# Inverse square roots moved to GpSimd, gelu's half of the product apart, narrower local weights, a new order

## The diff under test

The inverse roots of the norms and of the first layer norm are each made by two GpSimd operations, an add or a maximum and then a power of -0.5; the logarithm, the exponential, the clamp and the Newton steps on ScalarE and VectorE go away. The constants of sign and scale are adapted to it. The product of the gelu half becomes a step of its own (`gg`, three matmuls into two banks), ahead of that of the linear half (`ga`, three matmuls into two banks); gelu waits only for `gg`. ScalarE's tables are loaded where the list of its steps changes from one kind to the other, ahead of the waits of the step that needs them. The transposed weights of the local attention are copied and multiplied over 320 columns where they were 384. The estimated durations, the period (115.2741 to 115.3338) and nearly all planned starts are new, and so are the order on each engine and the use of banks and slots.

```diff
-            def rstd(b):
-                act.activation(xln[:], xmv[:, :, 1], ACT.Ln, bias=bias[:, 0:1]).then_inc(rstd_step, 1)
-                act.wait_ge(rstd_step, b + 1)
-                act.activation(xrs[:], xln[:], ACT.Exp, scale=-0.5).then_inc(end("rstd", b), 1)
...
-            def rnorm(b, l):
-                act.wait_ge(*done("clamp", b, l))
...
-                act.activation(lnn[:, l], ssc[:, l], ACT.Ln, scale=SS_SCALE).then_inc(rn_step, 1)
-                act.wait_ge(rn_step, i + 1)
-                act.activation(rn[:, l], lnn[:, l], ACT.Exp, scale=-0.5, bias=bias[:, 1:2]).then_inc(end("rnorm", b, l), 1)
...
-            def clamp(b, l):
-                dve.tensor_scalar(ssc[:, l], ss[:, l], 1e-24, None, ALU.max).then_inc(end("clamp", b, l), 1)
-            def rnorm_step(b, l):
-                dve.tensor_tensor(r2[:, l], rn[:, l], rn[:, l], ALU.mult).then_inc(newton_step, 1)
-                dve.tensor_tensor(r2[:, l], r2[:, l], ssc[:, l], ALU.mult).then_inc(newton_step, 1)
-                dve.scalar_tensor_tensor(out=rnn[:, l], in0=r2[:, l], scalar=-3.0, in1=rn[:, l], op0=ALU.add, op1=ALU.mult)\
-                    .then_inc(end("rnorm_step", b, l), 1)
...
+            def rnorm(b, l):
+                settle("rnorm", b, l)
+                for j in range(4):
+                    pool.wait_ge(*done("norms", b, l, j))
+                if b >= 1:
+                    pool.wait_ge(*done("ls_max", b - 1, l, FH - 1))
+                    for j in (2, 3):
+                        pool.wait_ge(*done("rot_sum", b - 1, l, j))
+                pool.tensor_scalar(ssc[:, l], ss[:, l], 1e-24, None, ALU.max).then_inc(pow_step, 1)
+                pool.wait_ge(pow_step, POWS[("rnorm", b, l)])
+                pool.tensor_tensor(rnn[:, l], ssc[:, l], minus_half[:, :].unsqueeze(2).broadcast_to([P, 4, FH]), ALU.pow)\
+                    .then_inc(end("rnorm", b, l), 1)
+
+            def xrstd(b):
+                settle("xrstd", b)
...
+                pool.tensor_scalar(xve[:], xmv[:, :, 1], LN_EPS, None, ALU.add).then_inc(pow_step, 1)
+                pool.wait_ge(pow_step, POWS[("xrstd", b)])
+                pool.tensor_tensor(xrs[:], xve[:], minus_half[:, :].broadcast_to([P, NT]), ALU.pow).then_inc(end("xrstd", b), 1)
...
             def ga_gelu(b, l):
-                act.wait_ge(*done("ga", b, l))
...
+                act.wait_ge(*done("gg", b, l))
                 for t in range(HCH):
                     m = HSZ[t]
-                    ins = act.activation(gel[0:m, t, :], bank("GA", b, l, t)[0:m, 0:S], ACT.Gelu, bias=cv(f"b1g{l}{t}")[0:m, :])
+                    ins = act.activation(gel[0:m, slot("GELS", b, l), t, :], bank("GG", b, l, t // 2)[0:m, S * (t % 2):S * (t % 2) + S],
+                                         ACT.Gelu, bias=cv(f"b1g{l}{t}")[0:m, :])
                 ins.then_inc(end("ga_gelu", b, l), 1)
-                act.preload_act_table_set(EXP_TABLES)
...
+            def table(name):
+                return "gelu_and_others" if name == "ga_gelu" else EXP_TABLES if name in ("st_exp", "f_rstd", "ls_exp") else None
...
+            for _, n in PLAN:
+                if n[0] in steps:
+                    if table(n[0]) not in (None, loaded):
+                        loaded = table(n[0])
+                        act.preload_act_table_set(loaded)
+                    steps[n[0]](*n[1:])
...
-                act.activation(PTs[:, slot("PTS", b, l, h)], bank("LT", b, l, h)[:, 0:3 * P], ACT.Copy).then_inc(end("lt_copy", b, l, h), 1)
+                act.activation(PTs[:, slot("PTS", b, l, h)], bank("LT", b, l, h)[:, 0:2 * P + WIN], ACT.Copy).then_inc(end("lt_copy", b, l, h), 1)
...
-                for k in range(3):
-                    ins = pe.transpose(bank("LT", b, l, h)[:, P * k:P * k + P], Pr[:, slot("PR", b, l, h), P * k:P * k + P], ident)
+                to, pr = bank("LT", b, l, h), Pr[:, slot("PR", b, l, h)]
+                for k, at in enumerate((0, P, P + WIN)):
+                    ins = pe.transpose(to[:, at:at + P], pr[:, P * k:P * k + P], ident)
...
-                            ins = pe.matmul(o, vv[:, 0, :], pp[:, 0:S], start=True, stop=False)
+                            ins = pe.matmul(o[:, 0:P + WIN], vv[:, 0, :], pp[:, 0:P + WIN], start=True, stop=True)
                         else:
-                            ins = pe.matmul(o[:, P:S], vv[:, 1, :], pp[:, S:S + P], start=False, stop=True)
+                            ins = pe.matmul(o[:, P:S], vv[:, 1, :], pp[:, P + WIN:S + WIN], start=False, stop=True,
+                                            skip_group_check=True)
...
+            def hidden(b, l, name, use, at):
+                pe.wait_ge(*done("f_h", b, 1 + l))
...
+                for t in range(HCH):
+                    m = HSZ[t]
+                    ins = pe.matmul(bank(use, b, l, t // 2)[0:m, S * (t % 2):S * (t % 2) + S], fw1[:, l, at + P * t:at + P * t + m],
+                                    hF[:, slot("HF", b, 1 + l)], start=True, stop=True)
+                ins.then_inc(end(name, b, l), 1)
+
+            def gg(b, l):
+                hidden(b, l, "gg", "GG", HID)
+
             def ga(b, l):
...
+                hidden(b, l, "ga", "GA", 0)
```

More of the change, by code:

```diff
@@ L41 @@
 SS_BIAS = 0.5 * math.log(SS_SCALE)
-MASKED = -1e25
+MASKED = 1e25
 HIGHEST = 3e38
@@ L93, in layer @@
                    closes=[("QKV", *vj)])
-                op("norms", *vj, on="dve", us=0.6, after=[("qkv_copy", *vj), ("rnorm_step", *before)], closes=[("QSQ", *vj)])
-                op("rot_sin", *vj, on="pool", us=1.5, after=[("qkv_copy", *vj)], opens=[("rot2", "ROT2", *vj)], closes=[("QS", *vj)])
-                op("rot_cos", *vj, on="dve", us=0.67, after=[("qkv_copy", *vj)], opens=[("rot1", "ROT1", *vj)], closes=[("QS", *vj)])
+                op("norms", *vj, on="dve", us=0.6, after=[("qkv_copy", *vj), ("rnorm", *before)], closes=[("QSQ", *vj)])
+                op("rot_sin", *vj, on="pool", us=2.0, after=[("qkv_copy", *vj)], opens=[("rot2", "ROT2", *vj)], closes=[("QS", *vj)])
+                op("rot_cos", *vj, on="dve", us=0.73, after=[("qkv_copy", *vj)], opens=[("rot1", "ROT1", *vj)], closes=[("QS", *vj)])
             else:
                 op("qkv_copy", *vj, on="act", us=0.48, after=[("qkv", *vj), ("lo", *before, 3)], closes=[("QKV", *vj)])
-        op("clamp", *v, on="dve", us=0.5, after=[("norms", *v, j) for j in range(4)])
-        op("rnorm", *v, on="act", us=0.49, after=[("clamp", *v)])
-        op("rnorm_step", *v, on="dve", us=0.58, after=[("rnorm", *v), ("ls_max", *before, FH - 1)])
+        op("rnorm", *v, on="pool", us=POW_US, after=[("norms", *v, j) for j in range(4)] + [("ls_max", *before, FH - 1)]
+           + [("rot_sum", *before, j) for j in (2, 3)])
         for j in range(4):
             vj = b, l, j
-            op("rot_sum", *vj, on="dve", us=0.6 if j < 2 else 1.33,
-               after=[("rot_sin", *vj), ("rot_cos", *vj)] + ([("rnorm_step", *v)] if j > 1 else []), closes=[("ROT2", *vj)])
+            op("rot_sum", *vj, on="dve", us=0.85 if j < 2 else 1.33,
+               after=[("rot_sin", *vj), ("rot_cos", *vj)] + ([("rnorm", *v)] if j > 1 else []), closes=[("ROT2", *vj)])
             op("turn", *vj, on="pe", us=0.5, lag=0.2, after=[("rot_sum", *vj), ("ls", *before, 3)], opens=[("bank", "TURN", *vj)], closes=[("ROT1", *vj)])
@@ L108, in layer @@
         for p in range(FH // 2):
-            op("ls", *v, p, on="pe", us=0.66, lag=0.2, after=[("turn_copy", *v, j) for j in range(4)] + [("rnorm_step", *v)] + ([("ls", *v, p - 1)] if p else []),
+            op("ls", *v, p, on="pe", us=0.66, lag=0.2, after=[("turn_copy", *v, j) for j in range(4)] + [("rnorm", *v)] + ([("ls", *v, p - 1)] if p else []),
                opens=[(kind, use, *v, 2 * p + z) for kind, use in (("bank", "LS"), ("sm", "SM")) for z in range(2)])
@@ L170, in ops @@
         for k in range(2):
-            op("mparts", b, k, on="dve", us=0.75, after=[("s_max", b, p) for p in range(PAIRS // 2 * k, PAIRS // 2 * k + PAIRS // 2)]
+            op("mparts", b, k, on="dve", us=0.79, after=[("s_max", b, p) for p in range(PAIRS // 2 * k, PAIRS // 2 * k + PAIRS // 2)]
                + [("mturn", b - 1, k)])
@@ L295 @@
 GATHER_US = 10.0
+POW_US = 1.5
 TABLE_US = 1.3
@@ new lines @@
+    "stats": {(): 214.92},
+    "xrstd": {(): 217.77},
+    "norm": {(): 227.57},
+    "xnt": {(): 231.19},
+    "h": {(): 230.25},
+    "xb": {(): 255.15},
+    "logit": {(): 272.27},
+    "hot": {(): 269.11},
+    "oht": {(): 278.8},
+    "oht_copy": {(): 277.25},
+    "oht_rows": {(): 279.74},
+    "qk": {(0,): 247.21, (1,): 259.24},
+    "qk_copy": {(0,): 258.89, (1,): 267.83},
+    "qk_split": {(0,): 276.34, (1,): 285.22},
+    "scatter": {(0,): 273.46, (1,): 287.89},
+    "sing": {(): 329.36},
@@ new lines @@
+    "sing_mask": {(): 336.39},
+    "v": {(): 315.03},
+    "v_copy": {(): 334.13},
+    "gather": {(0,): 292.18, (1,): 310.94},
+    "seg_rows": {(0,): 289.01, (1,): 336.56},
```

(132 more changed lines are left out.)

206 lines of the change are left out of this document (45 added, 161 removed), and 18 rows, old and new, of the table WHEN.

## The program it belongs to

```python
h = _layernorm(x) * (1 + ca) + sa                 # the first inverse root that moves
x = x + ga * attn(h)                              # two attentions of 16 heads of 8, one masked by segments
h = _layernorm(x) * (1 + cb) + sb
for l in range(2):                                # 8 heads of 64, window 64
    q, k, v = split(shift_token(h) @ wqkv[l])
    q = l2norm(q) * qs;  k = l2norm(k) * ksc      # the second inverse root that moves
    q, k = rotary_xpos(q, k)
    sim = where(mask, -finfo.max, 8 * q @ k.T)    # mask: i < j, or i > j + 64
    h = h + (softmax(sim) @ v) @ wo[l]
    a, g = split((layernorm(shift_token(h)) * lg + lb) @ w1[l] + b1)
    h = h + (a * gelu(g)) @ w2[l] + b2            # hidden size 341, exact gelu
x = x + gb * h
```

## Baseline

| | before |
|---|---|
| median of 3 runs | 3232.63 us (3232.3 to 3239.82) |
| profiled execution | 3240.58 us, span 3238.5 us |
| mean granted clock | 0.947 |
| PE busy | 2633.5 us (81%) |
| DVE busy | 2300.1 us (71%) |
| ACT busy | 2257.9 us (70%) |
| POOL busy | 1230.1 us (38%) |
| chain that ended last | PE 37%, DVE 23%, ACT 20%, issue 15%, POOL 3% |
| last step of a batch (L1203), first and last start | 267.1 and 3234.3 us, 32 times |
| the logarithm and the exponential of the inverse root (L863, L865) | 0.229 and 0.321 us, 64 times each |

### Its profile

One profiled execution on the slowest core, in us unless ns is written; L12 is line 12 of the kernel. 1 busy time (PEld: TensorE's weight loads), 2 busy tenths in 40 slices (PEclk: granted clock), 3 DMA queues, 4 the chain that ended last, 5 costly groups with the idle time before them and its releaser, 6 DMA issues.

```text
span 3238.5 us, 62953 instructions
## 1 busy us (share of the span) xinstructions
PE 2633.5 (81%) x19213; PEld 1537.7 (47%) x19213; DVE 2300.1 (71%) x6133; ACT 2257.9 (70%) x5571; POOL 1230.1 (38%) x2060
## 2 busy tenths in 40 slices
PE   2688888888888888888888888888888888888876
PEld 2344455444454444445444545544445444545443
DVE  3667778766778877777877667877777876777753
ACT  0477776767777777777777777677777677777673
POOL 1243434343434343443434343334343434333331
PEclk7799999999999999999999999999999999999997
DMA  2111100111100111100011100011110011110000
GB/s 99 34 34 36 32 26 20 31 36 36 33 24 20 31 36 36 35 26 26 22 36 36 35 28 24 21 36 35 36 30 26 18 35 36 36 32 24 16 3 2
DMA packets 97417, 98.30 MB, mean 30 GB/s; under 512 B 7428, under 2 KB 83652, under 8 KB 96964
## 3 DMA queue, kind: packets, MB, share of 16 engines
q1 hardware_dynamic: 97092, 94.29, 9.4%
HBM read 59.62 MB, written 29.36 MB: 27 GB/s over the span
## 4 chain that ended last, share of the span: by engine, by line
PE 37%; DVE 23%; ACT 20%; issue 15%; POOL 3%; DMA 1%; SPq 1%; DVEq 0%; ACTq 0%; POOLq 0%
PE banks L1420 4%; DVE negm L1050 4%; PE banks L1436 4%; ACT PT L823 3%; DVE ss L1123 3%; PE banks L1459 3%; PE banks L1447 3%; PE banks L1410 3%; PE banks L1299 2%; PE banks L1412 2%; PE banks L1332 2%; PE banks L1319 2%; PE banks L1387 2%; PE banks L1470 2%; DVE rot L1144 2%
## 5 line engine op out<-in xcount | busy, mean ns | idle before, releaser
L729 POOL TENSOR_SCALAR Pr<-Pr,rsum 128x128 f32<-128x128 f32 (+1 forms) x1024 | 393.3, 399 | 1072.1 <-DVE rsum L1175 1070.3
L1050 DVE TENSOR_REDUCE negm<-banks 128x4 f32<-128x1024 f32 x512 | 619.8, 1217 | 55.3 <-PE banks L1299 49.1
L823 ACT ACTIVATE PT<-banks 128x1024 f32<-128x1024 f32 x512 | 513.6, 1028 | 130.0 <-PE banks L1319 128.4
L761 POOL TENSOR_TENSOR rot<-qs,rope 128x256 f32<-128x256 f32 x512 | 492.6, 996 | 94.5 <-ACT qs L854 91.8
L1387 PE MATMUL banks<-fqkv,sh 128*128 128x512 f32 x768 | 376.9, 614 | 6.4 <-POOL sh L750 6.3
L879 ACT ACTIVATE Pr<-Sm,nmx 128x128 f32<-128x128 f32 x512 | 203.7, 398 | 245.2 <-DVE nmx L1169 239.0
L748 POOL COPY sh<-yT 64x256 f32<-64x256 f32 x128 | 63.4, 495 | 720.0 <-DVE yT L1196 391.3
L1420 PE MATMUL banks<-con,Pr 128*128 128x128 f32 x1536 | 274.9, 288 | 41.5 <-POOL Pr L729 29.3
L1332 PE MATMUL banks<-PT,vaug 128*32 128x256 f32 x4096 | 278.6, 390 | 17.6 <-ACT PT L823 17.4
L1299 PE MATMUL banks<-KA,QA 56*128 56x256 bf16 x2048 | 215.1, 291 | 91.4 <-DMA KA<-scratch 29.2
L887 ACT ACTIVATE PTs<-banks 128x384 f32<-128x384 f32 x512 | 241.2, 485 | 41.7 <-PE banks L1420 40.3
(11 more groups left out here) (181 smaller groups left out, 5363.7 us busy)
## 6 DMA issues: line engine op xcount, KB each, us to landing
scratch<-parts SPq DMA_DIRECT2D x64, 384.0 KB, 2.8
QA<-scratch SPq DMA_DIRECT2D x128, 96.0 KB
KA<-scratch SPq DMA_DIRECT2D x128, 96.0 KB
QA<-scratch SPq DMA_DIRECT2D x128, 64.0 KB
KA<-scratch SPq DMA_DIRECT2D x128, 64.0 KB
xt<-x_dram SPq DMA_DIRECT2D x32, 128.0 KB, 2.8
QA<-scratch SPq DMA_DIRECT2D x128, 32.0 KB
KA<-scratch SPq DMA_DIRECT2D x128, 32.0 KB
```

What stands on the lines that cost most here:

```text
L729: ins = pool.tensor_scalar(v, v, rsum[:, s, t:t + 1], 1.0, ALU.mult, ALU.mult)
L761: ins = pool.tensor_tensor(r[:, :, hf * z:hf * z + hf], q[:, :, hf * (1 - z):hf * (1 - z) + hf], sn[:, :, hf * z:hf * z + hf].broadcast_to ...
L823: act.activation(PT[:, slot("P", b, p)], pair("ST", b, p), ACT.Exp).then_inc(end("st_exp", b, p), 1)
L1050: dve.tensor_reduce(negm[:, :, :, p], pair("S", b, p), AX.X, ALU.max, negate=True).then_inc(end("s_max", b, p), 1)
```

## Expected

TensorE, 84% busy, was taken as nearest to its limit. Weighed savings of about 21 (VectorE), 18 (ScalarE) and 13 (TensorE), plus 25 us of waits, less 10 for the power, gave 67: 3232.6 - 67 = 3166 us, within 3105 to 3230.

## Timing with the edit

Change in run time: +5.8%.

The changed kernel takes 3423.64 us (median of 4 runs, 3421.63 to 3428.34) beside 3236.23 us for the kernel before on the same chip: the ratio is 1.058, with an interval of 1.0558 to 1.0602. It is 187 us slower, where 67 us less were forecast.

The account below looks back on a forecast made before the run.

Parts of the forecast that it names:

- TensorE is nearest to its limit: Mid-run, TensorE busy 194 of 231 us, 84%; the 95.7 us period still holds some 15 us waiting for late steps.
- 137.7 us of waiting for the clamp: Inverse root of the norms: ScalarE's wait for VectorE's clamp, 137.7 us in all, goes away.
- VectorE's share: Inverse root: clamp of 0.44 us and three operations of 0.19 us per layer leave VectorE, 65 us, worth about 21.
- 63 were put down: ScalarE's saved work: 35 us from the inverse root and 28 us from the narrower copy, worth about 18 us.
- The narrower copy: Copy of the transposed local-attention weights: from 486 to an estimated 430 ns, 512 times, 28 us.
- The narrower matmul: Local-attention matmul on TensorE: from 401 to about 345 ns, 512 times, 29 us, worth about 13.
- The table load: ScalarE's 1.28 us load comes before the product is ready; gelu waits for half of it; number of loads stays.
- I take off 10 us: Allowance for the GpSimd power standing between norms and scores, at an unmeasured price: 10 us off the gains.
- The slower case: Power of 128x32 on GpSimd at 6 us, late in 64 places, ending near 3290 us; chance of slower 0.13.
- 130 us net of the gains: Cost in the slower case, from a power some 4 us longer than the steps it replaces, in 64 places.
- the local weights queued behind the power: Slower case: on GpSimd the local weights wait behind the late power, part of the possible 130 us net cost.
- each engine's share of the chain: Weighing of savings by time on the chain of waits (37% TensorE, 23% VectorE, 20% ScalarE) over busy time.

## Afterwards

### Why the prediction was wrong

The forecast was 3166 us, from 3105 to 3230, against 3232.6 us before; the change took 3423.64 us, 5.8% more than the 3236.23 us beside it.

The main cause is the power of -0.5 over 128x32 on GpSimd. It takes 5.68 us, where the same engine subtracts the same two operands in 0.48 us, and it lies in the line from the norms to the last turned tile: norms, power, scaling on VectorE, transposes on TensorE, copy on ScalarE, scores. With that one operation exchanged for a subtraction, which leaves the inverse root out, and everything else as changed, the kernel took 3001.79 us, 7.3% less than the kernel before. So the power costs 422 us, 6.6 us for each of 64.

Point by point:

1. TensorE is nearest to its limit and waits for late steps of the others: right. It is busy 80% after the change and 84% without the power.
2. VectorE and ScalarE lose the work of the clamp, the logarithm, the exponential and the Newton step, and ScalarE its 137.7 us of waiting for the clamp: right in kind, with sizes off. VectorE's share was put at 65 us with three Newton operations of 0.19 us, but the first of them took 0.384 us on average, and the four operations that went had 77 us (28.3 + 24.5 + 12.3 + 12.3). Its busy time yet fell by only 45 us, as others grew: the three small operations that split the row maxima into two parts take 102 us where they took 52, and the scaled rotations 116.8 us where they took 88.5. ScalarE's busy time fell by 35 us where 63 were put down.
3. The narrower copy was put at 430 ns and takes 432. The narrower matmul was put at 345 ns and takes 351; that 29 us were put down for it and its busy time fell by 27 (167.2 to 140.1 us) is luck, since the trace has 1024 of them and not 512, each counted some 50 ns shorter, and only their overlap brings the sum down to 27 us. The table load comes ahead of gelu's wait, and VectorE's wait for gelu went from 116.4 to 87.8 us. One load is 1283 ns in the trace, the figure that the Trainium skill gives for the instruction itself (ScalarE: Activation LUTs, What ACT_TABLE_LOAD costs); the trace agrees, and there are 127 loads for the 64 gelu steps where there were 128.
4. "I take off 10 us" for the power is the step that failed. No row of the kernel before had a power on GpSimd, and the 10 us, 0.16 us for each of 64, had no row behind them. Against a subtraction in its place it is 422 us.
5. The slower case was named with the right mechanism in the main, a power of 6 us late in 64 places, and with too small a time, 3290 us. Its sum does not come out either: 64 times its own 4 us is 256 us, less 77 us of gains 179, which ends near 3412 us; 130 us net of the gains would be 3363 us. And what is late first is not the local weights queued behind the power, for which GpSimd stood idle 7.7 us in the stage that the timeline shows, but the factor itself and the fourth rotation. The delay is 6.6 us each on average. In one stage that can be set side by side, the first scores of the layer are 4.86 us later, and 1.46 us of longer matmuls at the low clock follow. Over the whole run TensorE is busy 2740.6 us with the power and 2513.2 us without it, for the same 19213 matmuls: of the 420.6 us by which the span is longer, 227.4 are longer matmuls and 193.2 are idling.
6. The gains were too small as well. They were put at 77 us before the power's 10 were taken off, and weighed by each engine's share of the chain. With a subtraction in the power's place they are about 235 us (a ratio of 0.9273), and that is with no real root at all. With the old root back, put by hand into the new order, the kernel took 3218.3 us, only 0.64% less than the kernel before beside it. The scaled rotations kept TensorE's weight loads waiting 176.8 us there, 78.4 us with the subtraction, and 93.6 us in the kernel before; so a good part of the gain hangs on a short root, or on a better place for the long one. A likely reason for the small forecast, which no run separates, is that a share of the chain prices an operation's own time, and not what follows from a shorter line between engines.

That the power is late by the line and not by GpSimd's load is shown by two runs. With the factor given at once and the power run behind it into an unused tile, with the fourth rotation queued behind that, the kernel took 3432.52 us; with that rotation moved ahead of the power and the rest the same, 3003.48 us, though GpSimd was busy 1696 us, and 1632 us in the changed kernel. To move only the rotation, with the factor still from the power, gained nothing (3431.37 us): then the factor itself is late. Both inputs of the scaled rotations have to be early.

The new order is not to blame. In the old order, with nothing but the power changed, the kernel took 3637.16 us, 12.3% more than the kernel before.

What stays open: how much of the 235 us is the new order and how much the short root, since the old root's place in the new order was set by hand; and whether a real root can be had in under 1 us, since 0.48 us is the time of a subtraction.

### What to carry to other kernels

Before an operation moves to an idle engine, time it there at its size: the power was twelve times the subtraction on the same operands. Then ask where its result is waited for: GpSimd was 38% busy and had gaps of over 7 us, and a power of 5.7 us costs nothing in such a gap, and 6.6 us in the line to the scores. A delay in the line costs more than itself when the engine that bounds the kernel idles through it and then works at the lower clock.

### What the runs showed of the hardware

- A power of 128x32 on GpSimd takes 5.68 us, of 128x2 0.72 us; the difference is 4.96 us for 30 columns, an estimated 0.165 us each if the time grows evenly. A subtraction of 128x32 takes 0.48 us.
- After 4.2 us in which TensorE was busy for 1.05 us, the granted clock was 0.71 over the next 2.5 us and 0.55 over the 6 us behind them, in which TensorE was busy 4.87 us. Without the power it stayed at 1.00 through the same stage.
- One and the same matmul group, the transposes of the rotated tiles, has a mean of 284 ns without the power and 362 ns with it.
